# Five waits moved in a fused attention and expert kernel on eight cores: the router's halves on GpSimd, a low half later, weight rows sooner, casts shared, constant products ahead of the heads

## The chip, the cores and the metric

One Trainium2 chip, all 8 of its cores, one launch. Each core has five engines: TensorE (PE), VectorE (DVE), ScalarE (ACT), GpSimd (POOL) and SyncE (SP). The metric is the device time in microseconds of the slowest core, the median of several runs.

## The reference, cut to what matters

The input is 4 sequences of 256 tokens with 256 features. Each core owns 128 tokens, half a sequence, and takes them through two layers with nothing exchanged between cores.

```python
x = x + L0_xattn(layernorm(x), ctx)        # one head: 256x128 queries and keys, softmax
x = x + L0_ffn(layernorm(x))               # router over 8 experts, top 2, plus a shared expert:
                                           #   act = silu(gu[..., :F]) * gu[..., F:]; y = act @ down
x = x + L1_xattn(layernorm(x), ctx, pos)   # 32 heads of 8, axial rotation of q and k, softmax, @ Wout + bout
x = x + L1_ffn(layernorm(x))               # gates = softmax of the top 2 of x @ gate_w (256x8)
                                           #   h = gelu(x @ w1 + b1); y = sum gates * (h @ w2 + b2), plus shared
```

All is float32 in and out. Where speed matters the kernel writes a float32 matrix as two float16 ones, a high half (the value cast to float16) and a low half (the value minus the high half), and takes three products of them in place of a float32 one.

## The kernel before

**Staging.** Everything is written by hand per engine: each engine has one list of instructions, executed in order, and semaphores (`wait_ge`, `then_inc`) join the lists. A wait holds back whatever stands behind it on that engine. All weights are in SBUF by about 40 us; SyncE issues the loads at the start in a fixed order.

**Layer 0 experts.** The 1,760 hidden columns go in five slabs of 384 (the last of 224), `SLABS`. For slab s, TensorE runs `hidden0(s)` (12 matmuls, L505), ScalarE `half0(s)` (a tanh, L836), VectorE `gated(s)` (L1014) and the weighting (L1118), TensorE transposes (`turn0`, L520) and multiplies down (`down0`, L533). TensorE's list is hidden0(0), hidden0(1), turn0(0), hidden0(2), turn0(1), down0(0), hidden0(3) and so on. The low halves of the slabs are made on GpSimd (L385), but for the second halves of slabs 3 and 4, which VectorE makes in `split0` (L1008).

**Layer 1 attention.** VectorE ends the second sum (xb, L1125), centres it (xn_q, L1131), finds the reciprocal root by three Newton steps (L1136, L1137) and rotates the queries (`rotate`, L288 to L298). Meanwhile GpSimd makes the high half of the first part of w1 (`high_part(0)`, L399, as soon as its load has landed), rotates the last queries and then makes all other halves of w1 and w2 (L399, L404): four high parts and four low parts in all. TensorE turns the queries (`queries_turn`, L590) and goes through 8 groups of 4 heads: `natural(g)` (logits, 2 matmuls of 512 columns, L608), whose row maximum VectorE takes (L1162), `max_turn` (L618), `logits` (L630), exponentials on ScalarE (L898) and `values` (L646). The results go back through `take_values` (VectorE, L1147), `back` (TensorE, L658), `divide` (VectorE, L1155 and L1156), `attn_turn` (L664) and `project` (L668) to the third sum (xc, L1174).

**Router halves.** After the eighth maximum VectorE casts the 128x16 router weights of layer 1 (`gate_h`, L1163), subtracts (`gate_l`, L1166) and works out a constant (eps_c, L1164 and L1167); `take_values(0)` stands behind them in its list.

**Layer 1 experts.** 10 hidden blocks of 128 in seven pieces (`PIECES1`: two shared blocks alone, three pairs, two alone). Per piece TensorE runs `hidden1(n)`, VectorE `normed(n)` (L1203), ScalarE `gelu(n)` (L930), VectorE `weighted(n)` for n of 2 and more (L1210), then the two halves of the result are made, and TensorE runs `down1(n)`. The halves of pieces 0 to 4 are cast on ScalarE (L937) and subtracted on GpSimd (L423); those of pieces 5 and 6 are both VectorE's (`split1`, L1215 and L1217). `weight_rows` (L726) spreads the gates over the partitions; `weighted` waits for it. The output is y (L1239) and its store.

**Constant products.** `stirred(k, times)` issues matmuls of 512 columns on a constant tile (L432) whose results nobody reads; they keep TensorE at work ahead of a wait.

## Time and profile before

| what | value |
|---|---|
| three timed runs | 85.08, 86.15, 86.19 us, median 86.15 |
| profiled execution | 86.38 us |
| its slowest core (core 2), first to last instruction | 84.6 us |
| spans of all eight cores | 77.5 to 84.6 us |
| busy in core 2's span | PE 80%, DVE 68%, POOL 61%, ACT 51% |

The time of the profiled execution is 1.78 us above the span of its slowest core: that much lies before the first and after the last instruction. Every time of a row below counts from the start of its own core's span. In rows, tiles that share memory carry one name (hid_h and hid_l also stand for the attention's and the last layer's tiles).

### The profile page before, as it was taken

How to read it: one execution, taken by the hardware profiler on the slowest of the kernel's cores; microseconds unless marked ns; L12 is line 12 of the kernel's file. 1: busy time of each engine (PE TensorE's matmuls, PEld its weight loads, DVE VectorE, ACT ScalarE, POOL GpSimd, SP SyncE). 2: the span in 40 equal slices, each digit the busy share in tenths (PEclk: the TensorE clock that was granted, in tenths of full speed). 3: DMA queues.
4: the chain of work that ended last, by engine and by line, in shares of the span. 5: the costliest groups of instructions: out<-in, count | busy, mean ns of one | idle time of the engine just before them, and what ended most of it. 6: DMA issues, size and time to landing. Idle time of an engine off the chain costs nothing.

```text
span 84.6 us, 1584 instructions; the slowest of 8 cores (77.5 to 84.6 us)
## 1 busy us (share of the span) xinstructions
PE 67.4 (80%) x542; PEld 43.9 (52%) x542; DVE 57.2 (68%) x178; ACT 43.3 (51%) x107; POOL 51.8 (61%) x62
## 2 busy tenths in 40 slices
PE   3996794999959999987286999994059988899770
PEld 1254351586627798854023676662055642798450
DVE  4498899888396522278998558889950527895760
ACT  4226891997942524194105657885005366197700
POOL 7428199999599994082899999999900000021800
PEclk9999999999999999999965579999655799999999
DMA  1979999999989888733231000000000000000001
GB/s 16 306 174 259 299 313 323 321 311 359 295 256 237 191 198 231 253 132 91 58 96 32 0 8 0 0 0 8 0 0 0 0 0 0 8 4 0 0 0 62
DMA packets 5706, 10.23 MB, mean 121 GB/s; under 512 B 601, under 2 KB 4290, under 8 KB 5698
## 3 DMA queue, kind: packets, MB, share of 16 engines
q1 hardware_dynamic: 5554, 10.09, 42.4%
q8 instruction: 4, 0.07, 0.3%
q10 hardware_dynamic: 144, 0.04, 0.3%
q14 instruction: 4, 0.03, 0.1%
HBM read 9.47 MB, written 0.13 MB: 114 GB/s over the span
## 4 chain that ended last, share of the span: by engine, by line
PE 49%; DVE 28%; issue 8%; ACT 7%; DMA 4%; POOL 1%; DVEq 0%
PE bank L505 8%; PE bank L533 7%; PE bank L646 5%; PE bank L630 5%; PE bank L608 5%; DMA tok_s<-in_tok 4%; DVE qa L1162 3%; PE bank L658 3%; DVE gate_h L1163 2%; DVE newton_q L1136 2%; PE bank L274 2%; PE bank L276 2%; PE bank L275 2%; PE bank L520 2%; PE bank L668 2%
## 5 line engine op out<-in xcount | busy, mean ns | idle before, releaser
L898 ACT ACTIVATE hid_h<-bank 128x512 f32<-128x512 f32 x16 | 9.6, 606 | 8.1 <-PE bank L630 8.1
L423 POOL TENSOR_TENSOR hid_l<-hid_l 128x256 f16<-128x256 f32 (+1 forms) x5 | 2.9, 581 | 16.2 <-ACT hid_l L937 16.2
L1162 DVE TENSOR_REDUCE qa<-bank 128x4 f16<-128x1024 f32 x8 | 9.7, 1227 | 3.2 <-PE bank L608 3.2
L399 POOL TENSOR_TENSOR w_h<-w_s,zero 128x1280 f16<-128x1280 f32 x4 | 9.4, 2353 | 3.4 <-DMA w_s<-in_w 3.4
L432 PE MATMUL bank<-stir 128*128 128x512 f16 x30 | 9.6, 429 | 1.3 <-POOL stir L364 1.3
L404 POOL TENSOR_TENSOR w_l<-w_s,w_h 128x1280 f16<-128x1280 f32 x4 | 10.4, 2610 | 0.2
L385 POOL TENSOR_TENSOR hid_l<-hid_s,hid_h 128x768 f16<-128x768 f32 (+1 forms) x6 | 9.2, 1554 | 1.3 <-ACT hid_h L786 1.3
L630 PEld LDWEIGHTS bank<-qmT,kz 128*128 128x128 f16 x64 | 5.6, 117 | 2.6 <-issue 1.0
L630 PE MATMUL bank<-qmT,kz 128*128 128x128 f16 x64 | 6.8, 255 | 0.1
L533 PE MATMUL bank<-down_s,act0T 128*128 128x256 f32 (+1 forms) x28 | 6.7, 379 | 0.0
L608 PE MATMUL bank<-kz,qT 128*128 128x512 f16 x16 | 6.2, 488 | 0.2 <-ACT qT L888 0.2
L646 PE MATMUL bank<-hid_h,va 128*32 128x128 f32 x128 | 6.1, 316 | 0.0
L786 ACT CAST hid_h<-hid_s 128x768 f16<-128x768 f32 (+1 forms) x8 | 6.0, 776 | 0.0
L658 PE MATMUL bank<-tok_s,hid_h 128*128 128x128 f32 x8 | 2.4, 396 | 4.1 <-DVE hid_h L1147 4.1
L533 PEld LDWEIGHTS bank<-down_s,act0T 128*128 128x128 f32 (+1 forms) x28 | 5.0, 190 | 0.5
L432 PEld LDWEIGHTS bank<-stir 128*128 128x128 f16 x30 | 3.1, 106 | 3.9 <-POOL stir L364 1.3
L380 POOL TENSOR_TENSOR hid_l<-hid_s,hid_h 128x384 f16<-128x384 f32 x4 | 3.6, 912 | 2.2 <-ACT hid_h L794 2.2
L836 ACT ACTIVATE half<-bank,half_factor 128x384 f32<-128x384 f32 (+1 forms) x5 | 2.8, 560 | 3.8 <-PE bank L505 3.7
L505 PE MATMUL bank<-hid_h,xnT_h_b 128*128 128x384 f16 (+1 forms) x20 | 4.6, 312 | 0.1
L1014 DVE SCALAR_TENSOR_TENSOR both<-half,bank 128x384 f32<-128x384 f32 (+1 forms) x5 | 2.6, 516 | 3.1 <-ACT half L836 3.1
L505 PE MATMUL bank<-hid_h,xnT_l_b 128*128 128x384 f16 (+1 forms) x20 | 4.7, 314 | 0.0
L505 PE MATMUL bank<-hid_l,xnT_h_b 128*128 128x384 f16 (+1 forms) x20 | 4.6, 312 | 0.0
(238 smaller groups left out, 173.1 us busy)
## 6 DMA issues: line engine op xcount, KB each, us to landing
hid_s<-in_hid SPq DMA_DIRECT2D x4, 768.0 KB, 10.3
w_s<-in_w SPq DMA_DIRECT2D x2, 1280.0 KB, 18.7
down_s<-in_down SPq DMA_DIRECT2D x1, 896.0 KB, 17.2
down_s<-in_down SPq DMA_DIRECT2D x1, 768.0 KB, 16.3
att_s<-in_att SPq DMA_DIRECT2D x1, 517.0 KB, 12.1
hid_s<-in_hid SPq DMA_DIRECT2D x1, 448.0 KB, 14.6
ctx_s<-in_ctx SPq DMA_DIRECT2D x1, 257.0 KB, 3.3
att_s<-in_att SPq DMA_DIRECT2D x1, 256.0 KB, 11.4
```

The source lines that it names most:

```text
L385: g.tensor_tensor(hid0_l[:, part], hid0_s[:, part], hid0_h[:, part], ALU.subtract).then_inc(hid0_low[s], 1)
L399: g.tensor_tensor(high, src, zero[:].to_broadcast(list(src.shape)), ALU.add).then_inc(w_high, 1)
L404: g.tensor_tensor(rest_of, src, high, ALU.subtract).then_inc(low, 1)
L432: mm(bank[:, k, 0:512], stir[:, 0:P], stir[:], start=True, stop=True)
L505: last = mm(place, rows["b"][:, c * P:(c + 1) * P], part, start=(kind == 0 and c == 0), stop=(kind == len(kinds) - 1 and c == DC - 1))
L533: last = mm(Y0, act0T[0:m, c], down0_s[0:m, c], start=(c == 0), stop=(c == NC0 - 1))
L608: last = mm(natural_place(g)[:, 2 * k:2 * k + 2], qT1[:, g], kz[:, 2 * k:2 * k + 2, g], start=True, stop=True)
L630: last = mm(logits_place(i)[:, j, t], kz[:, 2 * k + j, g, t * P:(t + 1) * P], qmT[:, g], start=True, stop=True)
L646: last = mm(place[r, at:at + P], va[:, t, HG * g + j], wT[:, (2 * g + j // 2) % WRING, j % 2, t], start=(t == 0), stop=(t == KT - 1))
L786: copy(hid0_h[:, piece0(s, k)], hid0_s[:, piece0(s, k)]).then_inc(hid0_high[s], 1)
L898: act(wT[:, i % WRING].rearrange("p j t q -> p (j t q)"), logits_place(i).rearrange("p j t q -> p (j t q)"), ACT.Exp, scale=SCALE).then_in ...
L1162: v.tensor_reduce(qa[:, HG * g:HG * (g + 1), MAXROW], natural_place(g), X, ALU.max, negate=True).then_inc(nmax_ready, 1)
```

## The change

It has these parts, in the order of the diff:

- **Router halves.** `gate_h` and `gate_l` are made on GpSimd, after the keys' rotation and ahead of `high_part(0)`; the constant eps_c becomes one instruction on VectorE, in the same place as before.
- **A new wait** ahead of `high_part(0)` on GpSimd, for xn_q.
- **Constant products.** Two more before the queries' transposes, one more before `queries_turn(0)`, three new ones on bank 6 before `max_turn(0)`.
- **Weight rows** go ahead of `hidden1(5)`.
- **Casts shared.** Of the last layer's pieces, VectorE casts 2, 3 and 6, ScalarE 0, 1, 4 and 5; GpSimd subtracts all but piece 6, which VectorE does. ScalarE's list becomes gelu(2), gelu(3), the transposed gates, gelu(4), gelu(5), gelu(6), high1(4), high1(5). Each piece has semaphores of its own.
- **Slab 3's low half.** VectorE makes it after the weighting of slab 1 and no longer after that of slab 0.

```diff
@@ -207,8 +207,9 @@
         attnT_psum, attnT_ready, y1_psum, base_ready = (
             sem(n) for n in ("attnT_psum", "attnT_ready", "y1_psum", "base_ready"))
 
-        row_psum, row_ready, hid1_psum, hid1_ready, act1T_ready, act1T_high, act1T_low, y_ready = (
-            sem(n) for n in ("row_psum", "row_ready", "hid1_psum", "hid1_ready", "act1T_ready", "act1T_high", "act1T_low", "y_ready"))
+        row_psum, row_ready, hid1_psum, hid1_ready, act1T_ready, y_ready = (
+            sem(n) for n in ("row_psum", "row_ready", "hid1_psum", "hid1_ready", "act1T_ready", "y_ready"))
+        act1T_high, act1T_low = ([sem(f"{n}{i}") for i in range(NC1 // 2 + 2)] for n in ("act1T_high", "act1T_low"))
 
 
         Q0, K0 = bank[:, 0, 0:S], bank[:, 3, 0:S]
@@ -258,7 +259,7 @@
         PIECES1 = [slice(n, n + 1) for n in range(SHARED_PIECES)]
         PIECES1 += [slice(n, n + 2) for n in range(SHARED_PIECES, NC1 - 2, 2)]
         PIECES1 += [slice(n, n + 1) for n in range(NC1 - 2, NC1)]
-        LATE = len(PIECES1) - 2
+        HIGH_BY_DVE, LOW_BY_DVE1 = (2, 3, 6), (6,)
         ROW = bank[:, 3, 0:P]
         ROWS = bank[:, 2:4].rearrange("p k (e t) -> p (k e) t", t=P)
 
@@ -404,6 +405,11 @@
                 g.tensor_tensor(rest_of, src, high, ALU.subtract).then_inc(low, 1)
 
             pool.wait_ge(zero_set, 1)
+            pool.wait_ge(tok_loaded, 16)
+            g.tensor_tensor(gate_h[:], gate_w[1], zero[:].unsqueeze(2).to_broadcast([P, DC, E]), ALU.add).then_inc(gate_split, 1)
+            pool.wait_ge(gate_split, 1)
+            g.tensor_tensor(gate_l[:], gate_w[1], gate_h[:], ALU.subtract).then_inc(gate_split, 1)
+            pool.wait_ge(xn_ready["q"], 1)
             high_part(0)
 
             pool.wait_ge(q_ready, 1)
@@ -418,9 +424,11 @@
                 low_part(n)
 
 
-            for n, piece in enumerate(PIECES1[:LATE]):
-                pool.wait_ge(act1T_high, n + 1)
-                g.tensor_tensor(act1T_l[:, piece], act1T[:, piece], act1T_h[:, piece], ALU.subtract).then_inc(act1T_low, 1)
+            for n, piece in enumerate(PIECES1):
+                if n in LOW_BY_DVE1:
+                    continue
+                pool.wait_ge(act1T_high[n], 1)
+                g.tensor_tensor(act1T_l[:, piece], act1T[:, piece], act1T_h[:, piece], ALU.subtract).then_inc(act1T_low[n], 1)
 
         @block.tensor
         def _(pe):
@@ -571,7 +579,7 @@
                 keys_turn(part)
 
 
-            stirred(2, 1)
+            stirred(2, 3)
             turn("q")
             pe.wait_ge(xnT_ready["q"], DC)
             pe.wait_ge(att_loaded, 16)
@@ -669,12 +677,13 @@
                 if k == DC - 1:
                     last.then_inc(y1_psum, 1)
 
-            stirred(2, 3)
+            stirred(2, 4)
             queries_turn(0)
             stirred(2, 1)
             natural(0)
             natural(1)
             queries_turn(1)
+            stirred(6, 3)
             max_turn(0)
             queries_turn(2)
             natural(2)
@@ -730,10 +739,8 @@
             def down1(n):
                 if n == 0:
                     pe.wait_ge(w2_low, 2)
-                if n < LATE:
-                    pe.wait_ge(act1T_low, n + 1)
-                else:
-                    pe.wait_ge(late_low, n - LATE + 1)
+                pe.wait_ge(act1T_high[n], 1)
+                pe.wait_ge(act1T_low[n], 1)
                 for i in range(PIECES1[n].start, PIECES1[n].stop):
                     c = ORDER1[i]
                     last = products(Y2, (act1T_h[:, i], act1T_l[:, i]), (w2_h[:, c], w2_l[:, c]), i == 0, i == NC1 - 1)
@@ -756,8 +763,8 @@
             hidden1(2)
             hidden1(3)
             hidden1(4)
+            weight_rows()
             hidden1(5)
-            weight_rows()
             down1(0)
             hidden1(6)
             down1(1)
@@ -934,7 +941,7 @@
 
                 piece = PIECES1[n]
                 sc.wait_ge(act1T_ready, n + 1)
-                copy(act1T_h[:, piece], act1T[:, piece]).then_inc(act1T_high, 1)
+                copy(act1T_h[:, piece], act1T[:, piece]).then_inc(act1T_high[n], 1)
 
             sc.wait_ge(ntop_ready[1], 1)
             act(gate_f[1][:], lg[1][:], ACT.Tanh, bias=ntop[1][:], scale=factor["c"][:, 0:1]).then_inc(gate_done[1], 1)
@@ -943,15 +950,14 @@
             gelu(1)
             high1(1)
             gelu(2)
+            gelu(3)
             sc.wait_ge(combT_psum, 1)
             nc.scalar.mul(combT[:], COMB_T, 0.5).then_inc(combT_ready, 1)
-            gelu(3)
-            high1(2)
             gelu(4)
-            high1(3)
             gelu(5)
+            gelu(6)
             high1(4)
-            gelu(6)
+            high1(5)
 
         @block.vector
         def _(dve):
@@ -1117,9 +1123,8 @@
                     weight = comb[0][:, e:e + 1] if e < E else factor2[:, 0:1]
                     last = v.scalar_tensor_tensor(act0[:, s % 2, a:z], both[:, s % 2, a:z], weight, up0_place(s)[:, a:z], ALU.mult, ALU.mult)
                 last.then_inc(act0_ready, 1)
-                if s == 0:
+                if s == 1:
                     split0(3, 1)
-                if s == 1:
                     split0(4, 1)
             dve.wait_ge(y0_psum, 1)
             v.scalar_tensor_tensor(xb[:], Y0, 1.0, xa[:], ALU.mult, ALU.add, accum_out=sum_q[:]).then_inc(xb_ready, 1)
@@ -1160,11 +1165,7 @@
             for g in range(G):
                 dve.wait_ge(nat_psum, g + 1)
                 v.tensor_reduce(qa[:, HG * g:HG * (g + 1), MAXROW], natural_place(g), X, ALU.max, negate=True).then_inc(nmax_ready, 1)
-            v.tensor_copy(gate_h[:], gate_w[1]).then_inc(gate_split, 1)
-            link(v.tensor_tensor(eps_c[:], rstd["q"][:], rstd["q"][:], ALU.mult))
-            dve.wait_ge(gate_split, 1)
-            v.tensor_tensor(gate_l[:], gate_w[1], gate_h[:], ALU.subtract).then_inc(gate_split, 1)
-            link(v.tensor_scalar(eps_c[:], eps_c[:], -0.5 * EPS, None, ALU.mult))
+            link(v.tensor_scalar(eps_c[:], rstd["q"][:], rstd["q"][:, 0:1], -0.5 * EPS, ALU.mult, ALU.mult))
             for piece in range(len(PIECES) - 1):
                 take_values(piece)
             for piece in range(len(PIECES)):
@@ -1209,12 +1210,15 @@
                 dve.wait_ge(gelu_done, n - SHARED_PIECES + 1)
                 v.scalar_tensor_tensor(act1T[:, piece], hid1[:, piece], 0.5, rows, ALU.mult, ALU.mult).then_inc(act1T_ready, 1)
 
-            def split1(n):
+            def high1(n):
                 piece = PIECES1[n]
                 dve.wait_ge(act1T_ready, n + 1)
-                v.tensor_copy(act1T_h[:, piece], act1T[:, piece]).then_inc(late_high, 1)
-                dve.wait_ge(late_high, n - LATE + 1)
-                v.tensor_tensor(act1T_l[:, piece], act1T[:, piece], act1T_h[:, piece], ALU.subtract).then_inc(late_low, 1)
+                v.tensor_copy(act1T_h[:, piece], act1T[:, piece]).then_inc(act1T_high[n], 1)
+
+            def low1(n):
+                piece = PIECES1[n]
+                dve.wait_ge(act1T_high[n], 1)
+                v.tensor_tensor(act1T_l[:, piece], act1T[:, piece], act1T_h[:, piece], ALU.subtract).then_inc(act1T_low[n], 1)
 
             dve.wait_ge(row_ready, 1)
             normed(0)
@@ -1227,14 +1231,16 @@
             normed(4)
             dve.wait_ge(rows_psum, 1)
             weighted(2)
+            high1(2)
             normed(5)
             weighted(3)
+            high1(3)
+            normed(6)
             weighted(4)
-            normed(6)
             weighted(5)
-            split1(5)
             weighted(6)
-            split1(6)
+            high1(6)
+            low1(6)
             dve.wait_ge(y2_psum, 1)
             v.tensor_tensor(y[:], xc[:], Y2, ALU.add).then_inc(y_ready, 1)
 
```

## Rows read from the trace of the kernel before

**Rows 1.** Cores 0 and 2: span and mean granted TensorE clock.
```profile
core 0: 82.5 us, clock 0.959
...
core 2: 84.6 us, clock 0.919
```

**Rows 2.** Core 2, chain that ended last, 55.5 to 62.3 us: start, us, what.
```profile
56.81 1.92 DVE gate_h L1163
...
58.94 2.40 issue
...
61.51 0.70 DVE hid_h L1147
```

**Rows 3.** GpSimd's timeline, core 2, same stretch: start, us, engine, line, tiles.
```profile
56.38 2.32 POOL L399 TENSOR_TENSOR w_h<-w_s,zero 128x1280 f16<-128x1280 f32 x1
58.78 2.60 POOL L404 TENSOR_TENSOR w_l<-w_s,w_h 128x1280 f16<-128x1280 f32 x1
```

**Rows 4.** TensorE's and VectorE's timelines, core 2, last head group to the third sum.
```profile
57.52 0.65 PE L646 MATMUL bank<-hid_h,va 128*32 128x128 f32 x16
62.26 0.69 PE L658 MATMUL bank<-tok_s,hid_h 128*128 128x128 f32 x2 [4.10 <-DVE hid_h L1147]
...
69.44 0.42 DVE L1174 SCALAR_TENSOR_TENSOR xc<-bank,xb_bout 128x256 f32<-128x256 f32 x1 [1.55 <-PE bank L668]
```

**Rows 5.** The same on core 1.
```profile
56.90 0.44 PE L658 MATMUL bank<-tok_s,hid_h 128*128 128x128 f32 x2 [2.30 <-DVE hid_h L1147]
...
62.37 0.42 DVE L1174 SCALAR_TENSOR_TENSOR xc<-bank,xb_bout 128x256 f32<-128x256 f32 x1 [1.55 <-PE bank L668]
```

**Rows 6.** Busy by stretch, core 2; after the DVE, ACT, POOL columns stands PEclk.
```profile
43.00:48.00 5.00, 4.25 (x23) 2.21 (x21) 4.46 (x5) 2.00 (x6) 5.00 (x4) 0.50 0.17 41
...
62.00:67.00 5.00, 4.74 (x48) 3.21 (x49) 1.09 (x5) 1.46 (x3) 0.00 (x0) 0.53 0.00 0
```

**Rows 7.** Line L1162 on cores 0, 1, 2: ns min/median/max, first and last start.
```profile
L1162 DVE TENSOR_REDUCE qa<-bank x8: 1221/1230/1232, 44.5 to 55.1; 128x4 f16<-128x1024 f32 x8
L1162 DVE TENSOR_REDUCE qa<-bank x8: 1214/1224/1232, 41.8 to 52.0; 128x4 f16<-128x1024 f32 x8
L1162 DVE TENSOR_REDUCE qa<-bank x8: 1212/1231/1232, 43.9 to 55.6; 128x4 f16<-128x1024 f32 x8
```

**Rows 8.** Core 2: slab 3's low half on VectorE.
```profile
22.46 0.96 DVE L1008 TENSOR_TENSOR hid_l<-hid_s,hid_h 128x768 f16<-128x768 f32 x1 [1.49 <-ACT hid_h L786]
```

**Rows 9.** TensorE's timeline, core 2: two of its waits, and five constant products.
```profile
24.84 0.55 PE L520 MATMUL bank<-tok_s,act 128*128 128x128 f32 x3 [1.04 <-DVE act L1118]
...
41.75 0.28 PE L590 MATMUL bank<-ident,qa 128*128 128x128 f16 x2 [2.13 <-DVE qa L298]
...
69.16 1.24 PE L432 MATMUL bank<-stir 128*128 128x512 f16 x5
```

**Rows 10.** VectorE and GpSimd on core 2, 36 to 39 us.
```profile
36.10 0.35 DVE L1131 TENSOR_SCALAR xn_q<-xb,less_q 128x256 f32<-128x256 f32 x1
...
37.35 1.30 DVE L1136 SCALAR_TENSOR_TENSOR newton_q<-rstd_q,nhalf_q 128x1 f32<-128x1 f32 x1
...
36.17 2.47 POOL L399 TENSOR_TENSOR w_h<-w_s,zero 128x1280 f16<-128x1280 f32 x1 [3.38 <-DMA w_s<-in_w]
```

**Rows 11.** VectorE on core 1: the same centring.
```profile
35.70 1.33 DVE L1131 TENSOR_SCALAR xn_q<-xb,less_q 128x256 f32<-128x256 f32 x1
```

**Rows 12.** VectorE and GpSimd on core 2, 11 to 14 us.
```profile
11.98 0.21 DVE L1085 TENSOR_SCALAR narrow_b<-rstd_a 128x1 f32<-128x1 f32 x1
...
11.32 2.65 POOL L380 TENSOR_TENSOR hid_l<-hid_s,hid_h 128x384 f16<-128x384 f32 x3 [0.16 <-ACT hid_h L794]
```

**Rows 13.** Core 2, the last layer's end: GpSimd and VectorE.
```profile
79.07 1.34 POOL L423 TENSOR_TENSOR hid_l<-hid_l 128x256 f16<-128x256 f32 x2 [0.22 <-ACT hid_l L937]
...
79.91 0.64 DVE L1217 TENSOR_TENSOR hid_l<-hid_l 128x128 f16<-128x128 f32 x1
```

**Rows 14.** Core 0, the third sum.
```profile
67.33 0.42 DVE L1174 SCALAR_TENSOR_TENSOR xc<-bank,xb_bout 128x256 f32<-128x256 f32 x1 [1.55 <-PE bank L668]
```

More of the change, by code:

```diff
@@ L183, in xattn_moe_kernel @@
         combT_psum, combT_ready = sem("combT_psum"), sem("combT_ready")
-        sum_ready, square_ready, factor_ready, gate_split, gelu_done, rows_psum, y2_psum, late_high, late_low = (
-            sem(n) for n in ("sum_ready", "square_ready", "factor_ready", "gate_split", "gelu_done", "rows_psum", "y2_psum", "late_high", "late_low"))
+        sum_ready, square_ready, factor_ready, gate_split, gelu_done, rows_psum, y2_psum = (
+            sem(n) for n in ("sum_ready", "square_ready", "factor_ready", "gate_split", "gelu_done", "rows_psum", "y2_psum"))
         qk0_psum, q0_ready, k0_ready, energy_psum, nmax0_ready, att_exp, att_ready = (
```

## The prediction

> **What bounds the kernel now.** I read the cores first, since the metric is the slowest of eight: core 2 takes 84.6 us at a mean granted clock of 0.919, core 0 82.5 at 0.959 [rows 1], while the best core (table) takes 77.5. The same program loses 7 us on one core and not on another, so the question is what differs. Then I read the chain that ended last on core 2. It leaves VectorE's eighth row maximum at 56.81 and then runs over 4.7 us of almost nothing: the cast of 128x16 router weights for 1.92, and 2.40 of "issue" in the subtraction, before the copy that TensorE needs starts at 61.51 [rows 2]. Beside it stands GpSimd's timeline: a high part of w2 from 56.38 to 58.70, a low part from 58.78 to 61.38 [rows 3]. The two tiny VectorE instructions end with the two large GpSimd ones to within 0.1 us. So VectorE waits for GpSimd here, with no semaphore between them, and TensorE sits idle for 4.10 [rows 4]. Last I read the clock by stretch: core 2 had 0.50 from 43 to 48 us and 0.53 from 62 to 67 [rows 6], the first after TensorE had waited 2.13 for the rotated queries [rows 9], the second after the 4.10. The path is thus VectorE and TensorE in turn, made longer at two places by GpSimd and then by the half-speed TensorE that the idle time leaves behind (level 1.2 instead of 2.4 GHz).
>
> **Router halves to GpSimd.** Removed from VectorE between the eighth maximum and the copy: a cast, a subtraction, and two instructions for eps_c, of which one remains. On core 2 the copy then starts at 56.81 + about 0.25 instead of 61.51. It isn't the last thing TensorE needs, though: the last values group ends at 57.52 + 0.65 = 58.17 [rows 4], and that is what is late next. From the first back-transpose to the third sum core 2 needs 69.44 - 62.26 = 7.18 [rows 4], core 1, whose clock stayed full, 62.37 - 56.90 = 5.47 [rows 5]. After the change the distance from the last maximum to the third sum is (58.17 - 56.81) + 5.47 = 6.8; it was 69.44 - 56.81 = 12.6 on core 2. **Gain on core 2: 5.8.** On core 0 the last maximum ends at 55.1 + 1.2 = 56.3 [rows 7] and the third sum starts at 67.33 [rows 14], 11.0 apart: gain 4.2. Core 1 goes from 62.37 - 53.2 = 9.2 to 6.8.
>
> Two doubts. First, the remaining eps_c has a tensor and a pointer scalar in SBUF. The nearest row is L1085, of just this form: 0.21 at 11.98, in the middle of a GpSimd stretch from 11.32 to 13.97 [rows 12]. So I take 0.2; the other end is one whole GpSimd instruction, 2.6. Second, GpSimd's two new instructions on 128x16 stand before its first high part, where it waited 3.38 for w1 to land [rows 10]; they hide there. Without that cover I would bound them by 0.1 below and 0.7 above.
>
> What the row shows of the mechanism is that a 128x256 centring takes 0.35 on one core and 1.33 on another [rows 10, 11], and that a Newton step on one element with two tensor inputs takes 1.30, to 38.65, where the high part ends at 38.64 [rows 10]. The Trainium skill, page "SBUF — State Buffer", section "SBUF: two separate sides", says that VectorE and GpSimd share one port pair under an exclusive lock that is held for a whole instruction, against VectorE instructions with two SBUF inputs or in a two-port mode. The trace agrees with the size of the stall. It speaks against two other parts of this change.
>
> **The new wait on xn_q.** It keeps w1's high part off the centring. On core 1 that frees 1.33 - 0.35 = 1.0. But whoever starts the high part after xn_q puts it over the Newton steps: if it starts 0.05 after xn_q ends and runs for 2.3 to 2.5, and the first two-input step would start 0.9 later and take 0.22, the step ends 1.3 late. Net, a core like core 1 loses about 0.3, a core like core 2, which already paid 1.30 - 0.22 = 1.1 there, loses nothing or 0.2. Queued behind the wait on GpSimd are the last queries' rotation and all other halves. Rotation waits for the root anyway; the halves end at 61.38 [rows 3], and the earliest reader that could meet them is the centring xn_c, some 0.7 after the third sum: on core 2 that is now 56.8 + 6.8 + 0.7 = 64.3, so a margin of 2.9 there, about 1 on a core with a full clock in the heads.
>
> **Slab 3's low half later.** VectorE waits 1.49 for ScalarE's cast and then works for 0.96 [rows 8] ahead of slab 1's gating, and TensorE waits 1.04 for that gating [rows 9]. With the order turned, TensorE's slabs run through, and everything up to xb comes 1.0 to 1.15 sooner; the low half, done by about 23.6, is read at 25.3, which hides it. The gain meets a wall at once: on core 2 GpSimd's high part starts when w1 has landed, at 36.17 [rows 10], whatever TensorE does, and the blocked Newton step ends 2.47 later as before. I credit 0.2 on core 2 and 0.4 on core 0; the ends are 0 and 1.15.
>
> **Constant products.** Two before the query transposes, one before queries_turn(0), three before max_turn(0). None is on the path: the first two cost the transposes some 0.5, hidden under the blocked Newton step (if the step weren't blocked, they would cost 0.5 in full). They are there for the clock. But the idle time ahead of the rotated queries isn't shortened by them: TensorE arrives 1.1 sooner, the queries hardly do, and 2.13 becomes 2.13 + 1.0 - 3 x 0.25 = 2.4 (five such products took 1.24 [rows 9]; lower end 1.7, upper 3.2, for a core whose w1 lands later). So I expect the first fall of the clock to remain on some cores. What I credit is that it comes back sooner: from first to last maximum core 2 took 11.7, core 0 10.6, core 1 10.2 [rows 7]. I take core 2 down from 11.7 to 10.8, **0.9**; ends 0 and 1.5.
>
> **Weight rows and shared casts.** The rows stand one hidden block (six products, 0.33) sooner, so the first weighting does too. The casts move from ScalarE, which was the slower side there, to VectorE. In the last 3 us before GpSimd ran two subtractions from 79.07 to 80.41, and VectorE's own 128x128 subtraction took 0.64 beside them [rows 13]; after them TensorE had six blocks in a row to do. With pieces 2 and 3 cast earlier, three or four of these blocks are out of the way before. I work the order out to a gain of **0.5**; ends -0.5 (two waits of half of the 1.34 that two subtractions took) and +0.9. The rule of that page of the Trainium skill speaks against this part: a float32 cast inside SBUF on VectorE would take the shared pair, and three of them now stand beside GpSimd's subtractions. By the rule, if two of them collide, the sum would be 80.2 and not 79.2.
>
> **Sum.** Core 2: 84.6 - 5.8 - 0.2 - 0.9 - 0.5 = 77.2. Core 0: 82.5 - 4.2 - 0.4 - 0.5 = 77.4, now the slowest. Plus the 1.78 outside the span: **79.2 us**. This is made against the profiled execution, 86.38, which lies 0.2 above the median 86.15; I leave that out.
>
> **Rivals.** (A) *The clock falls again*: idle of 2.4 to 3.2 before the queries gives the half clock for as long as core 2 had it, and on the core that is slowest. For it: 2.13 was enough on core 2. Against: the three products on bank 6 fill the next gap. Price 1.5 (11.7 against 10.2) plus 0.5 for the collision with the Newton step: 81.2. (B) *The tail gives back*: VectorE's three casts wait for GpSimd's subtractions, as its own subtraction did [rows 13]; against it stands that GpSimd, no longer fed by ScalarE alone, would have more time between them. Two waits of up to 0.67 turn the 0.5 gained into 0.5 lost: 80.2. The rule of the Trainium skill's page "SBUF — State Buffer" would have it so. (C) *The stall stays by another name*: eps_c waits for GpSimd after all, 2.6 plus 1.2 of lost clock: 83.0, against it [rows 12]; with xn_c caught too it would be within 2% of before. (D) *Slower*: after the idle time before the queries the clock stays at the low level. Core 2 paid 7.18 - 5.47 = 1.7 in a stretch with some 4.3 us at the low level, 0.4 per us. Over the 17 us from the first maximum to the third sum, all low, this makes 17 / 0.6 - 17 = 11, so 79.2 + 11 = 90. It decides from 17 us at the low level (7 / 0.4) on; on core 2 it had come back within 7, which speaks strongly against it.
>
> **Chances.** Forecast 0.50, A 0.25, B 0.12, C 0.07 (its worse form 0.03 of that), D 0.03, 0.03 for no effect. The range reaches from the sum with its better ends (0.4 more in the tail, 1.0 more in the slabs), 77.8, to A with B's price, 82.0. A measurement of this kernel tells about 2% from no change. Faster by over 2%: 0.93, within 0.04, slower 0.03.
>
> **What the profile after would show.** Right: no idle of TensorE above 1 us between the last values and the first back-transpose on any core, 6.8 us from last maximum to third sum on all, a full clock from 50 us on, and spans of the cores within 2.5 us of each other. The first Newton step at about 1.3 to 2 on every core. TensorE's 1.04 before turn0(1) gone. From the third sum to y 12.0, where core 2 had 12.5. Wrong: an eps_c row above 1 us, a 0.5 in the clock after 50 us, xn_c above 0.5 us, or last-layer casts on VectorE above 0.6.

## The result, and the profile after

The changed kernel took **79.33 us** (median of 4 runs, 78.95 to 79.63) where the kernel before took 85.80 beside it: ratio 0.924, 95% interval 0.912 to 0.937. On two other chips it took 80.04 against 85.87 (ratio 0.930, 0.916 to 0.945) and 79.51 against 85.87. The forecast of 79.2 was right in size. Three of its terms weren't, and they hid each other: the slabs gained more than I credited, and on the slowest core the new wait and the last layer gave that back. (Some executions of every kernel fall into a slower state, and the medians below hold them too; the faster ones alone give 79.69 for the changed kernel beside 80.97 for slab_back and 79.22, one execution, for no_more_stirs, and 79.34 beside 76.61 for newton_padded.)

The first view is again that of the cores, profiled execution of 78.95 us:

```profile
core 0: 76.4 us, clock 1.000
core 1: 75.2 us, clock 1.000
core 2: 76.8 us, clock 0.978
...
core 5: 77.2 us, clock 0.974
```

Beside [rows 1], the slowest core lost 7.4 us (84.6 to 77.2), and the cores now lie within 2.0 us. Core 5 stands in the place of core 2 from here on. This is VectorE, GpSimd and TensorE on core 5 behind the eighth maximum, the counterpart of [rows 2 to 4] (columns: start, us, engine, line, operation; idle before it and its releaser in brackets):

```profile
54.01 1.23 DVE L1167 TENSOR_REDUCE qa<-bank 128x4 f16<-128x1024 f32 x1 [0.38 <-PE bank L616]
55.15 0.20 DVE L1168 TENSOR_SCALAR eps_c<-rstd_q 128x1 f32<-128x1 f32 x1
55.38 0.69 DVE L1152 COPY hid_h<-bank 128x512 f32<-128x512 f32 x1
...
61.99 0.42 DVE L1175 SCALAR_TENSOR_TENSOR xc<-bank,xb_bout 128x256 f32<-128x256 f32 x1 [1.55 <-PE bank L676]
```
```profile
52.61 2.62 POOL L405 TENSOR_TENSOR w_l<-w_s,w_h 128x1280 f16<-128x1280 f32 x1
55.19 2.31 POOL L400 TENSOR_TENSOR w_h<-w_s,zero 128x1280 f16<-128x1280 f32 x1
```
```profile
55.94 0.64 PE L654 MATMUL bank<-hid_h,va 128*32 128x128 f32 x16
56.52 0.44 PE L666 MATMUL bank<-tok_s,hid_h 128*128 128x128 f32 x2
```

GpSimd is as busy as before, yet eps_c, with one tensor of one column and a pointer scalar, takes 0.20, and the copy starts 0.23 later. On core 5 it lies across the change from GpSimd's low part to its high part; on the other seven cores it lies inside one instruction of 2.6 us and takes 0.20 too, here on core 0:

```profile
54.50 0.20 DVE L1168 TENSOR_SCALAR eps_c<-rstd_q 128x1 f32<-128x1 f32 x1
```
```profile
53.05 2.62 POOL L405 TENSOR_TENSOR w_l<-w_s,w_h 128x1280 f16<-128x1280 f32 x1
```

The 4.10 that TensorE waited ahead of the first back-transpose are gone: 56.52 follows the values without a gap.

The stretch up to the heads, the counterpart of [rows 8 to 11]: TensorE, then VectorE, then GpSimd, core 5; the last row is GpSimd on core 0.

```profile
23.47 0.49 PE L528 MATMUL bank<-tok_s,act 128*128 128x128 f32 x3
...
40.54 0.28 PE L598 MATMUL bank<-ident,qa 128*128 128x128 f16 x2 [1.91 <-DVE qa L299]
```
```profile
34.68 0.35 DVE L1136 TENSOR_SCALAR xn_q<-xb,less_q 128x256 f32<-128x256 f32 x1
...
35.93 1.52 DVE L1141 SCALAR_TENSOR_TENSOR newton_q<-rstd_q,nhalf_q 128x1 f32<-128x1 f32 x1
```
```profile
35.12 2.32 POOL L400 TENSOR_TENSOR w_h<-w_s,zero 128x1280 f16<-128x1280 f32 x1 [2.00 <-DVE xn_q L1136]
```
```profile
35.56 2.32 POOL L400 TENSOR_TENSOR w_h<-w_s,zero 128x1280 f16<-128x1280 f32 x1 [2.32 <-DMA w_s<-in_w]
```

The slab's wait of 1.04 is gone. The high part starts 0.09 behind xn_q, and the first Newton step ends (35.93 + 1.52 = 37.45) with it (37.44). On core 0 it is the landing of w1 that starts it. TensorE then waits 1.91 for the rotated queries. A second collision stands further on, which the prediction didn't have. The last instruction of VectorE's rotation and GpSimd's addition of bout, core 5:

```profile
42.00 0.79 DVE L299 TENSOR_TENSOR qa<-turned,qa 128x64 f16<-128x64 f32 x1
```
```profile
41.99 0.72 POOL L420 TENSOR_TENSOR xb_bout<-xb,bout_s 128x256 f32<-128x256 f32 x1
```

The rotation's instruction starts 0.01 behind GpSimd's, ends with it (to 0.1) and takes 0.79. So it is on cores 0, 3 and 5; on the other five it starts 0.36 ahead of the addition and takes 0.48. On cores 1, 4 and 6 the first maximum stands 8.05 to 8.06 behind xb, on core 5 8.69.

Behind the wait of 1.91 the clock fell on core 5, and on five more of the eight. By stretch (busy us and instructions of PE, PEld, DVE, ACT, POOL; then the granted clock, the DMA's share, GB/s), beside [rows 6]:

```profile
42.00:46.00 4.00, 3.48 (x18) 1.72 (x17) 3.12 (x5) 1.22 (x3) 4.00 (x4) 0.57 0.14 36
...
50.00:54.00 4.00, 4.00 (x68) 2.56 (x61) 2.86 (x3) 3.15 (x8) 3.92 (x3) 1.00 0.00 0
```

The last layer, core 5. From the third sum (61.99) to y (74.50) it takes 12.51, as before (81.98 - 69.44 = 12.54):

```profile
67.98 1.04 PE L735 MATMUL bank<-tok_s,comb 128*128 128x128 f32 x8
```
```profile
69.46 0.42 DVE L1211 SCALAR_TENSOR_TENSOR hid_l<-hid_h,bank 128x256 f32<-128x256 f32 x1 [0.76 <-PE bank L735]
...
74.50 0.42 DVE L1245 TENSOR_TENSOR hid_l<-xc,bank 128x256 f32<-128x256 f32 x1 [1.50 <-PE bank L277]
```

The weight rows do start sooner, 5.99 behind the third sum and not 6.33. They end at 69.02, but the weighting that waits for them starts at 69.46. The chain of core 5 says what lies between:

```profile
69.05 0.41 issue
69.46 0.43 DVE hid_l L1211
```

All comparisons below can be made by stage, which is sharper than the total. The table gives the mean over the eight cores of each profiled execution, read from the VectorE rows of xb, of the maxima, of xc and of y ("heads": from the start of the first maximum to that of the last, 10.20 at a full clock; "to xc": from the end of the last maximum to the third sum).

| kernel | median us | xb at | xb to first max | heads | to xc | xc to y |
|---|---|---|---|---|---|---|
| before | 85.80 | 35.6 | 7.5 | 10.4 | 11.1 (9.1-13.1) | 12.54 |
| changed | 79.33 | 34.0 | 8.5 | 11.0 | 6.75 | 12.52 |
| no_router | 85.35 | 36.0 | 8.3 | 10.5 | 11.6 | 12.15 |
| router_only | 79.55 | 36.1 | 7.4 | 10.5 | 6.75 | 12.55 |
| one_input_newton | 79.17 | 35.5 | 7.0 | 10.4 | 6.75 | 12.52 |
| tail_back | 80.89 | 36.0 | 8.3 | 10.7 | 6.74 | 12.62 |
| after_again | 80.04 | 34.7 | 8.5 | 10.7 | 6.75 | 12.53 |
| padded | 80.62 | 34.8 | 8.5 | 10.6 | 6.75 | 12.20 |
| no_more_stirs | 80.67 | 34.7 | 8.8 | 10.9 | 6.75 | 12.53 |
| slab_back | 81.82 | 35.7 | 8.2 | 11.0 | 6.75 | 12.53 |
| after_third | 79.51 | 34.1 | 8.9 | 10.8 | 6.75 | 12.52 |
| router_only_again | 79.72 | 35.5 | 7.5 | 10.2 | 6.75 | 12.57 |
| no_q_wait | 79.51 | 34.1 | 8.7 | 11.0 | 6.75 | 12.54 |
| newton_padded | **76.83** | 34.3 | 6.88 | 10.20 | 6.75 | 12.19 |

Lines 3 to 6, 7 to 10 and 11 to 14 of the table each ran on one chip, beside the kernel before at 86.01, 85.87 and 85.87. On the first of these chips, and on some cores of the second, the granted clock was 0.81 for 4.5 to 15 us in and behind the slabs. In router_only core 3, without it, has xb at 35.02, and core 0, with 15 us of it, at 37.71: up to 2.7 us, whatever the edit. Medians of these two chips can't tell less than about 1 us apart.

### The profile page after: what moved, and what is told of

Its sections match the earlier page's. It is cut to its first block, busy times and chain, and to the rows that moved or that the text cites. A ratio compares the mean times of both kernels' runs of the same rounds, so it can differ in the third digit from the quotient of the medians.

```text
span 77.2 us, 1601 instructions; the slowest of 8 cores (75.2 to 77.2 us)
## 1 busy us (share of the span) xinstructions
PE 65.3 (85%) x548; PEld 42.6 (55%) x548; DVE 53.3 (69%) x175; ACT 43.1 (56%) x106; POOL 52.6 (68%) x65
## 4 chain that ended last, share of the span: by engine, by line
PE 52%; DVE 26%; ACT 8%; issue 5%; DMA 4%; POOL 1%; DVEq 0%
PE bank L513 12%; PE bank L541 8%; PE bank L654 6%; PE bank L638 5%; DMA tok_s<-in_tok 4%; PE bank L616 4%; DVE newton_q L1141 3%; PE bank L666 2%; PE bank L528 2%; PE bank L440 2%; PE bank L676 2%; ACT hid_h L905 1%; ACT hid_h L937 1%; DVE xn_b L1098 1%; DVE qa L299 1%
## 5 line engine op out<-in xcount | busy, mean ns | idle before, releaser
L440 PE MATMUL bank<-stir 128*128 128x512 f16 x36 | 11.7, 442 | 1.3 <-POOL stir L365 1.3
L405 POOL TENSOR_TENSOR w_l<-w_s,w_h 128x1280 f16<-128x1280 f32 x4 | 10.5, 2614 | 0.2
L431 POOL TENSOR_TENSOR hid_l<-hid_l 128x128 f16<-128x128 f32 (+1 forms) x6 | 3.3, 561 | 9.8 <-ACT hid_l L944 8.1
L440 PEld LDWEIGHTS bank<-stir 128*128 128x128 f16 x36 | 3.7, 109 | 4.4 <-issue 1.4
L638 PEld LDWEIGHTS bank<-qmT,kz 128*128 128x128 f16 x64 | 4.5, 100 | 2.9 <-issue 1.0
L638 PE MATMUL bank<-qmT,kz 128*128 128x128 f16 x64 | 5.6, 221 | 0.4
L616 PE MATMUL bank<-kz,qT 128*128 128x512 f16 x16 | 5.1, 414 | 0.2 <-ACT qT L895 0.2
L654 PE MATMUL bank<-hid_h,va 128*32 128x128 f32 x128 | 5.2, 279 | 0.0
L275 PE MATMUL bank<-xnT_h_c,w_h 128*128 128x128 f16 x20 | 3.6, 219 | 0.4 <-DVE xnT_l_c L1008 0.4
## 6 DMA issues: line engine op xcount, KB each, us to landing
hid_s<-in_hid SPq DMA_DIRECT2D x4, 768.0 KB, 10.4
att_s<-in_att SPq DMA_DIRECT2D x1, 256.0 KB, 11.6
```

The source lines that it names most:

```text
L405: g.tensor_tensor(rest_of, src, high, ALU.subtract).then_inc(low, 1)
L440: mm(bank[:, k, 0:512], stir[:, 0:P], stir[:], start=True, stop=True)
L616: last = mm(natural_place(g)[:, 2 * k:2 * k + 2], qT1[:, g], kz[:, 2 * k:2 * k + 2, g], start=True, stop=True)
L638: last = mm(logits_place(i)[:, j, t], kz[:, 2 * k + j, g, t * P:(t + 1) * P], qmT[:, g], start=True, stop=True)
L654: last = mm(place[r, at:at + P], va[:, t, HG * g + j], wT[:, (2 * g + j // 2) % WRING, j % 2, t], start=(t == 0), stop=(t == KT - 1))
```

## The experiments

**The router's part, away and alone.** Edit of no_router, against the changed kernel (router_only is the same lines the other way, in the kernel before):

```diff
-            g.tensor_tensor(gate_h[:], gate_w[1], zero[:]...., ALU.add)...
-            g.tensor_tensor(gate_l[:], gate_w[1], gate_h[:], ALU.subtract)...
-            link(v.tensor_scalar(eps_c[:], rstd["q"][:], rstd["q"][:, 0:1], -0.5 * EPS, ALU.mult, ALU.mult))
+            v.tensor_copy(gate_h[:], gate_w[1])...
+            link(v.tensor_tensor(eps_c[:], rstd["q"][:], rstd["q"][:], ALU.mult))
+            v.tensor_tensor(gate_l[:], gate_w[1], gate_h[:], ALU.subtract)...
+            link(v.tensor_scalar(eps_c[:], eps_c[:], -0.5 * EPS, None, ALU.mult))
```

> The changed kernel with the router's cast, its subtraction and both instructions of eps_c back on VectorE after the eighth maximum. Theory (the stall behind GpSimd was most of the gain): the two 128x16 instructions take 1.5 us and more again and end with the GpSimd instructions beside them, TensorE idles about 4 us before the first back-transpose, and the clock falls after it: 83.5 to 85. Rival (the gain of 6.5 came mostly from the earlier slabs and the fuller clock in the heads): under 81.5.

> The kernel before with the router's part alone: its halves on GpSimd ahead of the first high part of w1, eps_c in one instruction. By the terms of the sum core 2 comes to 84.6 - 5.8 = 78.8 and core 0 to 82.5 - 4.2 = 78.3, so 80.6. Rival (the parts need each other: with the late slabs and the clock low in the heads GpSimd's halves now meet the centring): 82 or more.

Measured: 85.35 (84.57 to 86.76) and 79.55 (79.26 to 80.43), with the kernel before at 86.01. The first is just above what I expected (83.5 to 85), on a chip with the 0.81 clock. The stall is back in it, VectorE and then GpSimd on core 6:

```profile
56.79 0.91 DVE L1164 CAST gate_h<-tok_s 128x16 f16<-128x16 f32 x1
57.61 0.15 DVE L1165 TENSOR_TENSOR eps_c<-rstd_q 128x1 f32<-128x1 f32 x1
57.80 2.17 DVE L1167 TENSOR_TENSOR gate_l<-tok_s,gate_h 128x16 f16<-128x16 f32 x1
```
```profile
55.05 2.62 POOL L405 TENSOR_TENSOR w_l<-w_s,w_h 128x1280 f16<-128x1280 f32 x1
57.63 2.32 POOL L400 TENSOR_TENSOR w_h<-w_s,zero 128x1280 f16<-128x1280 f32 x1
```

The cast ends at 57.70, GpSimd's low part at 57.67; the subtraction ends at 59.97, the high part at 59.95. On each of the eight cores, here and in the kernel before, both 128x16 instructions end within 0.05 of the end of one of GpSimd's. Both readings of the total say the same: this part is the whole gain. That was more than I expected of it alone (80.6), and leaves the other four parts together with nothing measurable. The rival of no_router, that the slabs and the clock made the gain, is out.

**The two of them on one chip.**

> The changed kernel once more, as the measure for the three that run with it on this chip: 79.3 to 80.0; 8.0 to 9.1 from xb to the first maximum, 11.4 with a full clock and up to 12.7 with one fall from there to the end of the last maximum.

> The kernel before with the router's part alone, beside the changed kernel on one chip, to weigh the other four parts together. By what single edits showed (slabs 1.1, constant products 0.5, tail 0.1, less what the new wait costs) the changed kernel should be 0.7 or more faster than this. Rival (the new wait puts every core's Newton step behind w1's high part and takes the rest back): the two within 0.3 of each other.

Measured 79.51 (78.99 to 80.96) and 79.72 (79.17 to 80.86): the rival holds, the other four parts are worth 0.2 in the total. The stages of the table show where they went. xb comes 1.4 sooner in the changed kernel (34.1 against 35.5), but the first maximum stands 1.4 further behind it (8.9 against 7.5), and the heads take 0.6 longer, as the low clock reaches into them on seven cores. Without the four parts it fell too, on three cores, but was back by the first maximum or within 0.1 us of it, and the heads took 10.20 on all eight.

**The slabs by themselves.**

```diff
-                if s == 1:
+                if s == 0:
                     split0(3, 1)
+                if s == 1:
                     split0(4, 1)
```

> The changed kernel itself, on this chip. Theory: 79.3 again; the third sum 6.75 behind the last maximum and y 12.5 behind the third sum on all cores. In the four runs so far several cores had a granted clock of 0.81 in the stage of the slabs (22 to 38 us), which the first profile of the changed kernel did not; if that belongs to the chip or the execution, it shows here too and costs up to 1.5.

> The changed kernel with slab 3's low half back behind slab 0's weighting. TensorE's wait of 1.04 ahead of the transposes of slab 1 returns. The prediction's wall (w1's landing sets the Newton step): 79.3 plus 0.2 to 0.4. Theory now (w1 had landed on all cores by the time the queries' sum was there, so there is no wall): xb 1.0 to 1.1 later, and the time 80.4.

Measured 80.04 (79.28 to 80.50) and 81.82 (80.74 to 82.53), where 80.4 was expected; the ratios to before are 0.930 (0.916 to 0.945) and 0.946 (0.932 to 0.959), so the intervals touch, but the mean span of all cores in all runs differs by 1.2 (76.96 and 78.17), and TensorE's wait is back on core 5:

```profile
24.87 0.55 PE L528 MATMUL bank<-tok_s,act 128*128 128x128 f32 x3 [1.05 <-DVE act L1124]
```

xb comes 1.0 later, as both theories had it, and the end 1.1 later (y at 75.4 against 74.3). The expectation overstated one thing: w1 had not landed in time on all cores (GpSimd's row on core 0 in the section on the result waits for the DMA). The wall is there on some cores and in some executions, and not on others.

**The wait on xn_q.** Taken away by deleting pool.wait_ge(xn_ready["q"], 1); xn_q has no other link to that instruction.

> The changed kernel without GpSimd's wait for xn_q ahead of w1's high part; w1 lands at 33 to 35 us. The prediction's step: cores whose w1 has landed by then get a centring of 1.0 to 2.1 in place of 0.35 and a short Newton step, and come out 0.3 sooner, the others lose nothing: 79.3 to 79.6. Rival (with the slabs 1.1 sooner the high part would anyway start about where xn_q ends on most cores): same time, with the first Newton step still at 1.3 to 1.8 on four cores or more.

Measured 79.51 (78.76 to 79.64), the same as the changed kernel beside it. On seven cores w1 landed behind xn_q, and nothing changed. On core 0 it landed early, and there the price of the wait can be read (GpSimd, then VectorE):

```profile
33.11 2.32 POOL L400 TENSOR_TENSOR w_h<-w_s,zero 128x1280 f16<-128x1280 f32 x1
```
```profile
34.70 0.89 DVE L1135 TENSOR_SCALAR xn_q<-xb,less_q 128x256 f32<-128x256 f32 x1
```

The centring pays 0.5, no Newton step pays anything, and the first maximum comes 6.2 behind xb. With the wait it comes 8.05 at the earliest. So the wait costs such a core 1.9. The core that I had worked out 0.3 for, core 1 of the kernel before, needed 6.78: there it is 1.3. Core 0's span was 73.7 where the others had 76.0 to 77.8. The price doesn't reach the median, because the slowest of the eight cores has its w1 late with or without the wait. In after_third, core 1 (VectorE, then GpSimd) shows that it need not be the first of the six two-input instructions that is caught (the first, second, third and sixth were), here the last:

```profile
36.55 0.22 DVE L1141 SCALAR_TENSOR_TENSOR newton_q<-rstd_q,nhalf_q 128x1 f32<-128x1 f32 x1
36.80 2.17 DVE L1142 SCALAR_TENSOR_TENSOR rstd_q<-newton_q,rstd_q 128x1 f32<-128x1 f32 x1
```
```profile
36.62 2.33 POOL L400 TENSOR_TENSOR w_h<-w_s,zero 128x1280 f16<-128x1280 f32 x1 [3.79 <-DMA w_s<-in_w]
```

**The constant products.** The three edits undone: stirred(2, 3) to (2, 1), (2, 4) to (2, 3), stirred(6, 3) left out.

> The changed kernel without its six extra constant products (two ahead of the queries' transposes, one ahead of queries_turn(0), three ahead of max_turn(0)). Theory of the prediction: the clock falls longer on the slowest core; from first to last maximum up to 12.9 as core 2 had before, against 12.2 to 12.7 in the changed kernel: 79.5 to 80.2. Rival (they bought nothing, since the clock fell on six cores of eight with them too): 79.3, or 0.3 less, as the transposes come 0.5 sooner.

Measured 80.67 (79.22 to 83.32) beside 80.04: not told apart by the total. By stage the first maximum comes 0.3 later behind xb, and the heads take 0.3 longer (10.94 against 10.68), one profiled execution each. The first 0.3 isn't the clock's. It is the rotation's last instruction, which took 0.79 beside GpSimd's addition on six cores here and on two in after_again; whether the products have a part in that is not shown. The second is. Core 7 of no_more_stirs, then core 6 of the changed kernel's first profile, each the core with the longest heads:

```profile
42.20:48.90 6.70, 5.51 (x43) 3.67 (x45) 5.32 (x5) 3.55 (x9) 6.62 (x4) 0.50 0.09 23
```
```profile
42.20:45.50 3.30, 3.30 (x14) 1.65 (x13) 2.67 (x3) 0.81 (x3) 3.30 (x3) 0.50 0.25 62
45.60:49.00 3.40, 3.16 (x42) 1.88 (x41) 2.36 (x2) 2.81 (x7) 3.32 (x3) 1.00 0.02 5
```

Without the products four cores stayed at the low level for more than 6 us, as core 2 did in [rows 6]; with them no core of any profile here stayed for more than 3.5 in the heads. So they don't prevent the fall, and the clock comes back sooner, as the prediction's step said.

**The last layer.** tail_back sets weight_rows() behind hidden1(5) and the casts as they were before (pieces 2, 3 by ScalarE; piece 5 cast and subtracted by VectorE).

> The changed kernel with the last layer's order of before: weight rows behind the sixth hidden block, pieces 2 and 3 cast by ScalarE, piece 5 cast and subtracted by VectorE. By the term of the sum (0.5) it takes 79.8, third sum to y 13.0. By the trace of the changed kernel (12.5 from third sum to y, as before) it takes 79.3 and the distance is 12.5.

Measured from the third sum to y: 12.62 on all cores, against 12.51: 0.1, and the term of 0.5 is out. (The total, 80.89, is of the chip with the 0.81 clock in the slabs.) Yet no_router, with the new last layer, had 12.15, 0.39 less than before, on all cores. So the last layer's edits do gain 0.4, but not when the router's halves are away from VectorE. On its core 4 VectorE's rows stand at the same places behind the third sum as on core 5 of the changed kernel, to 0.05, up to the weighting, which is at 7.11 there and at 7.47 here. What differs ahead of it is how many instructions VectorE has had. Of VectorE's three casts in the changed kernel the second alone met a subtraction of GpSimd under way (core 5):

```profile
70.77 0.33 DVE L1216 CAST hid_l<-hid_l 128x256 f16<-128x256 f32 x1
```
```profile
70.29 0.67 POOL L431 TENSOR_TENSOR hid_l<-hid_l 128x256 f16<-128x256 f32 x1 [1.39 <-DVE hid_l L1216]
```

It was not held to the end of the subtraction (70.96). The edit of padded moves VectorE's place by eight instructions:

```diff
             v.memset(kz_words[:, 0:KZ_CUT], 0.0).then_inc(kz_set, 1)
+            for _ in range(8):
+                link(v.memset(spare_v[:], 0.0))
```

> The changed kernel with eight linked memsets of one column on VectorE at 3.0 us, where it waits 1.05 for a load; nothing else. In every kernel with the router's halves on GpSimd the first weighting starts 7.47 to 7.48 after the third sum, whether the weight rows end 7.04 or 7.37 after it; in the one with them on VectorE (four instructions more ahead of it) it started at 7.11. Theory (VectorE's stream of instructions itself is late at one place of the program, where a new stretch of code begins): the place moves eight instructions ahead, the weighting starts at 7.1, y comes 12.15 after the third sum, 79.3 becomes 79.0. Rival (the weighting waits for something that the router's place changes on the other engines): 7.47 and 12.5 as before, same time.

Measured: the weighting at 7.14 to 7.16, y at 12.18 to 12.21, on every core; the rival is out. Padded, TensorE then VectorE on core 0 (third sum at 61.98):

```profile
67.98 1.04 PE L735 MATMUL bank<-tok_s,comb 128*128 128x128 f32 x8
```
```profile
69.12 0.42 DVE L1213 SCALAR_TENSOR_TENSOR hid_l<-hid_h,bank 128x256 f32<-128x256 f32 x1 [0.39 <-PE bank L735]
```

The queue of loaded code shows a packet that moves with it. This is the DMA view of the changed kernel, 69.9 to 70.2 on core 5 (8.1 behind the third sum), and of padded, 67.5 to 67.8 on core 0 (5.7 behind it); in the kernel before it lay 6.3 behind, and in no_router 6.4:

```profile
q14 instruction: 1, 0.01, 8.6%
```
```profile
q14 instruction: 1, 0.01, 8.3%
```

The total doesn't show the 0.33 (80.62 beside 80.04); the stage does. The Trainium skill, page "Runtime: NRT & Kernel Launch", section "Instruction fetch mechanics", says that code comes in blocks of 256 instructions and that the cost of crossing into the next is mostly hidden. The trace shows a packet of code that comes earlier when VectorE's list is longer ahead of it. That the 0.36 is the cost of the crossing is not shown: in the changed kernel the packet stands 0.6 behind the start of the late weighting.

**Newton steps with one tensor input.**

```diff
-                link(v.scalar_tensor_tensor(newton["q"][:], rstd["q"][:], nhalf["q"][:, 0:1], rstd["q"][:], ALU.mult, ALU.mult))
-                link(v.scalar_tensor_tensor(rstd["q"][:], newton["q"][:], 1.5, rstd["q"][:], ALU.add, ALU.mult))
+                apart_step("q", rstd["q"])
```

> The changed kernel with the three Newton steps for the queries' root written as instructions with one tensor input and pointers to scalars, the form of the former root steps; same arithmetic. Theory (the first two-input step waits for w1's high part, and one-input instructions don't, as eps_c showed with 0.20): the first step takes 0.2 and not 1.5, the rotations start up to 1.3 sooner, TensorE's idle time before the rotated queries falls from 1.9 to under 1: 78.0, less if the clock no longer falls at 42 us. Rival 1: the rotation, which has two tensor inputs, waits for the same high part instead, and the gain is under 0.4. Rival 2: a pointer scalar counts as an input too: no change.

> The changed kernel with both mendings: the Newton steps for the queries' root with one tensor input each, and eight linked memsets on VectorE at 3.0 us. From xb to the first maximum 6.9 in place of 8.0 to 9.1, from the third sum to y 12.2 in place of 12.5: 1.2 + 0.3 less than the changed kernel, so 78.0 to 78.3, where that takes 79.5 to 79.8. Rival (the clock falls elsewhere and gives it back): within 0.5 of the changed kernel.

Measured for one_input_newton: 79.17 (78.31 to 80.19) where 78.0 was expected, on the chip with the 0.81 clock, which puts xb at 35.5 and not 34.0; the first maximum comes 7.0 behind it, and not 8.5, so both rivals are out for the mean. Together with the eight memsets the steps give **76.83** (76.22 to 77.78) beside 79.51 for the changed kernel: 2.7 less, and more than the 1.5 that I expected. Core 0 of newton_padded, VectorE, GpSimd, TensorE:

```profile
36.37 0.27 DVE L1054 TENSOR_SCALAR newton_q<-rstd_q,nhalf_q 128x1 f32<-128x1 f32 x1
```
```profile
35.55 2.32 POOL L400 TENSOR_TENSOR w_h<-w_s,zero 128x1280 f16<-128x1280 f32 x1 [1.98 <-DVE xn_q L1138]
```
```profile
39.82 0.28 PE L598 MATMUL bank<-ident,qa 128*128 128x128 f16 x2 [0.75 <-DVE qa L299]
```
```profile
core 0: 74.3 us, clock 1.000
core 1: 74.4 us, clock 0.997
...
core 3: 73.9 us, clock 1.000
```

The step takes 0.27 in the middle of the high part. The first maximum comes 6.87 to 6.95 behind xb on all cores (on four of them w1 lands behind xn_q): that is 2.0 less on average. Of this 1.35 is the Newton steps; the rest is mostly the rotation, whose last instruction now ends ahead of GpSimd's addition and takes 0.21. TensorE waits 0.75 for the queries, its clock stays full, and the heads take 10.20 on all eight, 0.6 less. The third term is the 0.33 of the last layer; xb was 0.2 later. 2.0 + 0.6 + 0.3 - 0.2 = 2.7, the difference of the medians. With the blocked step went the differences between the cores: the spans lie within 0.5 us. The second collision is not ruled out by the edit, though. In one_input_newton w1 landed 2.0 behind xb on core 3, later than on any core of newton_padded, and there the rotation was caught (VectorE, GpSimd):

```profile
41.02 0.79 DVE L299 TENSOR_TENSOR qa<-turned,qa 128x64 f16<-128x64 f32 x1
```
```profile
41.01 0.72 POOL L420 TENSOR_TENSOR xb_bout<-xb,bout_s 128x256 f32<-128x256 f32 x1
```

The first maximum of that core stands 7.85 behind xb, its clock fell, and its heads took 11.4.

## Why the prediction came out, step by step

- **What bounds the kernel**: right, and shown. VectorE stood behind GpSimd's instructions with no semaphore between them; with the two 128x16 instructions on VectorE the stall is back on all eight cores, ending with GpSimd's instructions to 0.05.
- **Router**: 6.75 from last maximum to third sum on every core of every kernel with the router's halves on GpSimd, where I had 6.8; gain 12.6 - 6.75 = 5.9 on core 2 (5.8 forecast) and 4.2 on core 0 (4.2). eps_c took 0.20 (0.2). The two instructions on GpSimd were hidden. Rival C is out.
- **The new wait on xn_q**: the mechanism was right (Newton 1.5 to 1.8 on all cores of the first profile), its price was too small: 1.3 on a core like core 1 and 1.9 on one whose w1 is earlier still, not 0.3. I had credited 1.0 for the freed centring; but VectorE waits 0.3 there for ScalarE's sum of squares anyway, and the rotation lies further under GpSimd's instructions when it starts later: its rows add up to 4.3, or 4.95 where the last one is caught, and to 3.8 on core 1 before. For core 2 I had said nothing or 0.2, and 8.47 became 8.53.
- **Slab 3's low half**: mis-sized. The term was 0.2 to 0.4; the single edit measured 1.0 to 1.2. I let the landing of w1 stand as a wall for every core, but on most cores of the first profile it had landed by then. It is a wall only on some.
- **Constant products**: the wait for the queries was 1.91 to 2.25 in the first profile, up to 2.7 in later ones (2.4 forecast), and the clock fell on six cores, as the step said. The heads took 11.0 on core 2 (10.8) but 11.3 to 11.4 on cores 5 and 6. So rival A came true in part: on core 5 the fall cost 1.1 (11.3 against 10.2) of A's 1.5.
- **Weight rows and shared casts**: the term of 0.5 failed, it measured 0.03. Rival B is not what took it: the casts on VectorE took 0.29, 0.33 and 0.23. That tests the port less than it seems. The first had no GpSimd instruction beside it, the third started 0.05 ahead of GpSimd's subtraction, and only the second met one under way, over that one's last 0.19. Held to its end, a cast of 0.29 would have taken 0.48. So the rule of the shared pair in the Trainium skill's page "SBUF — State Buffer", which I had set against this part, was not borne out in the one case of overlap. It is not refuted for casts in general: the cast of gate_h, 0.21 at its shortest, took 0.91 in the rows of no_router. The 0.4 that the edit is worth in itself went into VectorE's late stream of instructions, which the router's part had moved onto that very spot.
- **Sum**: 77.2 for core 2 (76.8 measured), and 77.4 for core 0 as the slowest. Core 0 took 76.4; the slowest was core 5 with 77.2. So the match of the total is in part luck. On core 2 the slabs gave 1.26 where 0.2 was credited net, the heads 0.7 and not 0.9, the last layer 0.02 and not 0.5. On core 5, whose w1 had landed early in the kernel before, xb came 2.9 sooner, and the first maximum 1.4 and the heads 1.1 later behind it than before. Rival D is out: the clock came back after one stretch. Two numbers at the edge of the prediction don't add up: A's price and B's together give 82.2 and not 82.0, and the items of the chances give 0.91 for faster by over 2%, not 0.93. The result lies far from both.

What stays open: why the clock fell on six cores and not on cores 0 and 1, with the same waits, and whether the VectorE stall is the load of code itself or something that goes with it; only its place was moved, and the packet with it.

## What to carry to other kernels

When a tiny VectorE instruction takes a microsecond, look for the GpSimd instruction that ends with it, and first see whether the tiny one can be written with one tensor input of one column and pointer scalars, before moving or delaying the large one: the wait moved the collision from one place to the next, and the form took the Newton steps out of it. One tensor input alone isn't enough. The cast of gate_h (128x16) and the centring (128x256) have one too, and both were held: 0.91 in the rows of no_router, 1.33 in [rows 11]. Price each edit also by its stage on all cores, since eight cores that end together hide a gain and a loss of equal size. And if a wait ends at no releaser, shift the program by a few instructions and see whether the wait moves.

## What the runs showed that I had not expected

- VectorE was late by 0.36 at one place of its program, on every core and in every kernel with that many VectorE instructions ahead, and eight memsets, 0.95 in all, in an idle place at the start removed it.
- On one column, an instruction with one tensor input and two pointer scalars took 0.27 in the middle of a 2.3 us GpSimd instruction; the form with two tensor inputs, 0.22 when free, took 1.3 to 2.3 there.
- The granted clock had a level of 0.81 for 4.5 to 15 us from the slabs on, on some chips and cores, with TensorE busy for 14.88 of 15.10 us there (no_router, core 0); no edit here brought it on or took it away.
- The rotation's last instruction started 0.01 us behind GpSimd's addition on 34 cores of the fourteen profiles. On 31 of them it took 0.79, on three 0.21.
